# Local attention: half of the turned queries evicted by VectorE, and a new order of calls on every engine around the key transposes

## Chip, cores and metric

The kernel runs on all 8 cores of one Trainium2 chip. Each core computes 512 tokens of one of two sequences by itself; no data passes between cores. The time of a run is the device time of its slowest core, in microseconds (us). Engines are called PE (TensorE, matmul), PEld (its weight load), DVE (VectorE), ACT (ScalarE), POOL (GpSimd) and SP (SyncE, which issues DMAs).

## The reference

The reference is one block: a recurrent attention layer with a feed-forward part, and then six layers of local attention with a feed-forward part each. Only those six layers matter here:

```python
for i in range(DEPTH):                       # 6 layers, 16 heads of 64, window 32
    x = attn_layer(shift_tokens(x), Wqkv[i], q_scale[i], k_scale[i], Wo[i]) + x
    x = ffn_layer(shift_tokens(x), ln_g[i], ln_b[i], W1[i], b1[i], W2[i], b2[i]) + x
```
```python
def attn_layer(x, Wqkv, qs, ksc, Wo):
    ...
    q = l2norm(q) * qs
    k = l2norm(k) * ksc
    ...
    q = q * cos * scale + rotate_half(q) * sin * scale
    k = k * cos * inv + rotate_half(k) * sin * inv
    out = local_attention(q, k, v)
    ...
    return out @ Wo
```

In `local_attention` each window of 32 queries sees its own 32 keys and the 32 before them; the scores are scaled by 8, masked, put through a softmax and multiplied with the values. `ffn_layer` is a layer norm, a projection to two halves, one of them through gelu, their product, and a projection back.

## The kernel before

The six layers are one function, `windowed_layers`. A core works on a region of 768 tokens in tiles of 128 tokens; the later layers need fewer tiles, so there are N = 33 of them over all layers, 32 of which compute attention (`ATTENDS`). The feed-forward part takes two tiles at once. There are 17 such parts, 12 of them 256 tokens wide, the others 34 to 170; `WOVEN` says after which tile each is woven in (every second round, mostly).

Every engine has one loop over i, written out by hand, and its order is the order of the calls in that loop. Nothing else schedules: each call waits for semaphores at its head and counts one up at its end. One turn of the loop, a round, works on several tiles at once: in PE's round i the queries and keys of tile i + 2 are projected, those of tile i + 1 transposed and multiplied, and the probabilities of tile i transposed and multiplied with the values.

The life of one tile, with the engine and the names that the steps below use: `tokens` (POOL) copies the shifted input to xs. `queries` and `keys` (PE, L2008) project it to PSUM. `squares` (ACT) squares that, `square_sums` (DVE, L2332) sums it by head, `norms` (ACT, three small activations, L2159 to L2161) makes the inverse norm rn. `query_parts` and `key_parts` (DVE, L2291 to L2293) form the products with the rotary tables, which `table` (POOL, L1976) prepared; `add_q` and `add_k` (POOL, L1982 and L1986) add the two parts, in SBUF. `query_norm` and `key_norm` (DVE, L2309) multiply qr and kr by rn, in SBUF. `turn_q` and `turn_k` (PE, L2033) transpose qr into the PSUM banks S0 and kr into O0; `turned_q` (ACT, L2169, two activations, one for the even and one for the odd heads) and `turned_k` (ACT, L2181) evict them to qt and kt. `similar` (PE, L2058) computes the scores in two halves, `masked` (DVE, L2338) adds the mask, `from_maximum` (DVE, L2347 and L2348) subtracts the maximum, `softmax` (ACT, L2195) takes the exponential into pr, `sums` (DVE, L2355 and L2356) sums the rows and inverts the sums, `probabilities` (POOL, L1992) multiplies pr by them. `turn_p` (PE, L2070) transposes pr, `turned_p` (ACT, L2203) evicts it, `outputs` (PE, L2083) multiplies with the values, `mixed` (PE, L2093) with wo, and `add_output` (DVE, L2363) adds the result to the residual in xb. PSUM has eight banks, two each for projections, feed-forward, S0 and O0; S0 serves transposed queries, scores and values in turn, O0 transposed keys, transposed probabilities and outputs. So `turn_k` waits for `add_output` of two tiles earlier, and `turn_p` for the eviction `turned_k`.

The feed-forward part p runs as `ff_values` (ACT, from xb), `ff_sum` (PE), `ff_center` (DVE, L2369), `ff_squares` (ACT), `ff_sum` again, `ff_rstd` (ACT, with a table load), `ff_normed` (DVE, L2375, the scaling), `ff_shift` (ACT), three times `ff_in` (PE, L2112), `ff_gelu` (ACT, L2254) and `ff_hidden` (DVE, L2381), and at last `ff_out` (PE) and `ff_residual` (DVE, L2388), whose result `tokens` of the next layer reads.

## Time and profile before

| | us |
|---|---|
| median of 3 runs | 1561.83 |
| lowest and highest | 1560.95, 1562.02 |
| the profiled execution, its own time | 1559.37 |
| its span on the slowest core, 7 | 1557.6 |
| spans of the eight cores | 1546.0 to 1557.6 |

The span is the time from the first to the last instruction that the profiler saw on a core; the execution's own time has 1.8 us more around it. A timeline gives the start and the length of each instruction. "Idle before" is the time in which an engine stood ahead of an instruction, with the instruction that ended it behind an arrow. The granted clock is the mean share of TensorE's full clock of 2.4 GHz in a stretch; it has two levels, 1.0 and 0.5. Instructions on one engine overlap a little, so two of 1.21 us in a row may start 1.13 us apart.

### The profile page before, as it was taken

The numbers are of one execution on the slowest core, as the hardware profiler recorded it, in microseconds if no ns is written. First come the engines' busy times: TensorE is split into PE (matmuls) and PEld (weight loads), VectorE is DVE, ScalarE is ACT, GpSimd is POOL, SyncE is SP. The second block draws the span as 40 slices with busy tenths as digits, with TensorE's granted clock in tenths as the row PEclk, the third lists the DMA queues.
The fourth block names the chain that finished last, engine by engine and source line by source line (L and its number), as shares of the span: only waits on it lengthen the run. The fifth ranks groups of instructions, "written<-read, shape, count | busy, mean of one in ns | idle before, by whom it ended". The sixth has DMA issues, their size and how long they took to land. (4 is left out here: it accounts for less than half of the span.)

```text
span 1557.6 us, 54205 instructions; the slowest of 8 cores (1546.0 to 1557.6 us)
## 1 busy us (share of the span) xinstructions
PE 1211.5 (78%) x22822; PEld 894.8 (57%) x22822; DVE 1171.6 (75%) x2972; ACT 905.2 (58%) x1831; POOL 699.4 (45%) x678
## 2 busy tenths in 40 slices
PE   4145888888898889988754788888888888888875
PEld 2034666666676667766521466666566565666663
DVE  4578999889898988852234888887788888888861
ACT  4245555555566666642121577777667777777763
POOL 0326566666676767762101444343344443344420
PEclk8566878778788889887575899999999999999996
DMA  2200000000000000000023000030030030120000
GB/s 53 61 1 1 4 3 4 4 3 4 3 4 3 4 4 4 4 4 4 2 72 102 15 25 28 29 100 29 28 100 28 28 100 28 55 74 28 23 21 21
DMA packets 23363, 43.17 MB, mean 28 GB/s; under 512 B 4849, under 2 KB 15537, under 8 KB 22354
## 3 DMA queue, kind: packets, MB, share of 16 engines
q1 hardware_dynamic: 23122, 39.71, 8.8%
q8 instruction: 181, 2.97, 0.8%
q14 instruction: 60, 0.49, 0.1%
HBM read 22.27 MB, written 0.26 MB: 14 GB/s over the span
## 5 line engine op out<-in xcount | busy, mean ns | idle before, releaser
L2008 PE MATMUL ps<-layer_wqkv,xs 128*128 128x512 f32 x392 | 194.0, 619 | 22.1 <-POOL xs L1967 12.5
L1451 DVE TENSOR_TENSOR_SCAN ps<-small_consts,ps 128x64 f32<-128x64 f32 x512 | 149.8, 293 | 22.9 <-DVE rc_resets L1405 0.9
L538 POOL TENSOR_TENSOR rc_state_decayed<-rc_state,rc_p 128x256 f32<-128x256 f32 x128 | 91.8, 717 | 91.3 <-DVE rc_state L1466 90.1
L2058 PE MATMUL ps<-kt,qt 128*64 128x64 f32 x2048 | 83.4, 242 | 56.0 <-ACT kt L2181 56.0
L1992 POOL TENSOR_TENSOR pr<-pr,rs 128x1024 f32<-128x1024 f32 x32 | 60.9, 1902 | 141.8 <-DVE rs L2356 141.8
L1438 DVE TENSOR_TENSOR ps<-rc_thresholds,ps 128x60 f32<-128x60 f32 x512 | 112.8, 220 | 10.5
L1965 POOL COPY xs<-xa 64x160 f32<-64x160 f32 x33 | 10.2, 309 | 240.4 <-PE ps L2008 182.8
L2058 PEld LDWEIGHTS ps<-kt,qt 128*64 128x64 f32 x2048 | 75.2, 154 | 71.0 <-issue 71.0
L2008 PEld LDWEIGHTS ps<-layer_wqkv,xs 128*128 128x128 f32 x392 | 70.1, 196 | 79.0 <-issue 76.6
L2203 ACT ACTIVATE pt<-ps 64x512 f32<-64x512 f32 x128 | 75.6, 591 | 60.5 <-PE ps L2070 58.6
L780 PE MATMUL ps<-rc_ux,rc_kd_rows 32*64 32x128 f32 x1024 | 68.0, 337 | 27.4 <-DVE rc_ux L1460 25.2
L2154 ACT ACTIVATE squares<-ps 128x1024 f32<-128x1024 f32 x65 | 66.5, 1024 | 38.1 <-PE ps L2008 37.8
L1986 POOL TENSOR_TENSOR kr<-kr,k_parts 128x1024 f32<-128x1024 f32 x33 | 77.8, 2357 | 15.4 <-DVE k_parts L2293 13.0
L1982 POOL TENSOR_TENSOR qr<-qr,q_parts 128x1024 f32<-128x1024 f32 x32 | 77.3, 2415 | 14.1 <-DVE q_parts L2293 14.1
L2332 DVE TENSOR_REDUCE rn<-squares 128x16 f32<-128x1024 f32 x65 | 78.4, 1206 | 0.0
L1466 DVE TENSOR_TENSOR rc_state<-rc_state_decayed,ps 128x256 f32<-128x256 f32 x128 | 53.0, 414 | 31.8 <-PE ps L780 30.2
L2169 ACT ACTIVATE qt<-ps 64x1024 f32<-64x1024 f32 x64 | 65.3, 1020 | 19.8 <-PE ps L2033 18.4
L2083 PEld LDWEIGHTS ps<-pt,vs 128*64 128x64 f32 x2048 | 63.6, 140 | 18.8 <-ACT pt L2203 13.5
L2309 DVE TENSOR_TENSOR qr<-qr,rn 128x1024 f32<-128x1024 f32 x32 | 66.5, 2078 | 9.2 <-ACT rn L2161 9.2
L2083 PE MATMUL ps<-pt,vs 128*64 128x64 f32 x2048 | 68.1, 226 | 1.7 <-ACT pt L2203 1.7
L1460 DVE TENSOR_TENSOR rc_ux<-ps,small_consts 128x128 f32<-128x128 f32 x128 | 36.3, 283 | 41.7 <-PE ps L771 41.2
L2338 DVE TENSOR_TENSOR s<-ps,masks 128x512 f32<-128x512 f32 x64 | 43.0, 684 | 32.5 <-PE ps L2058 32.0
(321 smaller groups left out, 3544.6 us busy)
## 6 DMA issues: line engine op xcount, KB each, us to landing
vs<-vs SPq DMA_DIRECT2D x33, 384.0 KB, 3.5
layer_wqkv<-in_wqkv SPq DMA_DIRECT2D x6, 1536.0 KB, 9.2
vs<-vs SPq DMA_DIRECT2D x32, 128.0 KB, 3.6
layer_wo_pairs<-in_wo SPq DMA_DIRECT2D x6, 512.0 KB, 9.5
layer_w<-in_w SPq DMA_DIRECT2D x6, 341.0 KB, 7.5
layer_w<-in_w SPq DMA_DIRECT2D x6, 192.0 KB, 6.7
x_stream<-in_x SPq DMA_DIRECT2D x4, 256.0 KB, 5.9
gate_wff<-in_L_attn_Wff SPq DMA_DIRECT2D x3, 256.0 KB, 4.2
```

Source lines behind the costliest of these rows:

```text
L538: return pool.tensor_tensor(out, x, y, ALU.mult)
L780: ins = pe.matmul(ps[HALF[k // 2], DS + k % 2, 0:2 * DK], kdx[QUAD[k], par, t, :], ux[QUAD[k]].rearrange("p m v -> p (m v)"), start=True, ...
L1438: dve.tensor_tensor(at_link(k)[:, :, :, 1:], of_block, at_link(k)[:, :, :, 0:1].broadcast_to([P, 2, 2, NTH]), ALU.is_gt).then_inc(q["above ...
L1451: dve.tensor_tensor_scan(links[:, to:to + SCAN], s.ratios, links[:, link(k):link(k) + SCAN], 0.0, ALU.mult, ALU.add).then_inc(q["resets"], 1)
L1982: pool.tensor_tensor(qr[:], qr[:], t2[:], ALU.add).then_inc(q["q_added"], 1)
L1986: pool.tensor_tensor(kr[:], kr[:], t3[:], ALU.add).then_inc(q["k_added"], 1)
L2008: ins = pe.matmul(ps[:, bank0 + m, :], xs[:, j % 2, HALO:HALO + TILE], wqkv[:, l % 2, col + 512 * m:col + 512 * m + 512], start=True, stop ...
L2058: ins = pe.matmul(ps[HALF[k], S0 + f, 64 * m:64 * m + 64], qt[:, m, n, :], kt[:, m, WIN * n:WIN * n + 2 * WIN], start=True, stop=True)
L2083: ins = pe.matmul(ps[HALF[e], O0 + k, 64 * m:64 * m + 64], vs[:, j % 2, 1 - k, DH * (2 * m + e):DH * (2 * m + e) + DH], pt[:, m, 2 * k + e ...
L2154: act.activation(sq[:, k, :], two(QK0), ACT.Square).then_inc(q[("q_squared", "k_squared")[k]], 1)
L2203: act.activation(pt[HALF[f], 4 * h:4 * h + 4, :, f, :].rearrange("p m n i -> p (m n) i"), ps[HALF[f], O0 + h, :].rearrange("p (n i) -> p n ...
L2332: dve.tensor_reduce(dst, heads(sq[:, k, :]), AX_X, ALU.add).then_inc(q["ssq"], 1)
```

## The change

`turned_q` on ACT keeps the even heads (partitions 0 to 63). The odd heads (partitions 64 to 127) are copied from PSUM by a new `turned_q` on DVE, with a semaphore of its own, `qt_in_odd`; the scores wait for both. `outputs` on PE and `from_maximum` on DVE are split into their halves, so that other calls can stand between them. The four loops run over more turns (from -5 to N + 3), in which calls for tiles that don't exist do nothing, and their calls stand in a new order. POOL's loop begins at another call, but its calls follow each other as before.

```diff
                 pool.wait_ge(q["tabs_in"], 32)
-                for i in range(-1, N + 2):
-                    tile(add_q, i - 1)
-                    tile(tokens, i)
-                    tile(add_k, i - 1)
+                for i in range(FIRST, LAST):
                     tile(probabilities, i - 2)
                     tile(table, i + 1)
+                    tile(add_q, i)
+                    tile(tokens, i + 1)
+                    tile(add_k, i)
...
                     if f == 0:
-                        pe.wait_ge(q["qt_in"], 2 * before(j) + 2)
+                        pe.wait_ge(q["qt_in"], before(j) + 1)
+                        pe.wait_ge(q["qt_in_odd"], before(j) + 1)
                         pe.wait_ge(q["kt_in"], j + 1)
...
-                def outputs(j):
+                def outputs(j, k):
                     if not ATTENDS[j]:
                         return
-                    pe.wait_ge(q["pt_in"], 4 * before(j) + 4)
-                    pe.wait_ge(q["v_in"], j + 1)
-                    pe.wait_ge(q["v_shifted"], 32 * j + 16)
-                    for k in range(2):
...
+                    if k == 0:
+                        pe.wait_ge(q["pt_in"], 4 * before(j) + 4)
+                        pe.wait_ge(q["v_in"], j + 1)
+                        pe.wait_ge(q["v_shifted"], 32 * j + 16)
+                    for m in range(PAIRS):
+                        for e in range(2):
...
                 pe.wait_ge(q["cleared"], 1)
-                for i in range(-2, N + 1):
+                for i in range(FIRST, LAST):
                     tile(queries, i + 2)
-                    ff(ff_sum, i, 0)
+                    tile(mixed, i - 1)
                     tile(turn_q, i + 1)
                     tile(turn_k, i + 1)
+                    ff(ff_sum, i, 0)
+                    tile(turn_p, i, 1)
                     ff(ff_sum, i, 1)
+                    tile(turn_p, i, 0)
                     tile(similar, i + 1, 0)
-                    tile(turn_p, i, 1)
                     tile(similar, i + 1, 1)
                     ff(ff_in, i, 0)
-                    tile(turn_p, i, 0)
                     tile(keys, i + 2)
                     ff(ff_in, i, 1)
-                    tile(outputs, i)
+                    tile(outputs, i, 0)
                     ff(ff_in, i, 2)
                     tile(values, i + 1)
                     ff(ff_out, i)
-                    tile(mixed, i)
+                    tile(outputs, i, 1)
...
@@ -2165,9 +2169,8 @@
                         return
                     past(act, "sim", 2 * before(j))
                     act.wait_ge(q["q_t"], before(j) + 1)
-                    for e in range(2):
-                        act.activation(qt[HALF[e], :, :, WIN * e:WIN * e + WIN].rearrange("p m w i -> p (m w) i"),
-                                       two(S0)[HALF[e]].rearrange("p (n i) -> p n i", i=WIN), ACT.Copy).then_inc(q["qt_in"], 1)
+                    act.activation(qt[HALF[0], :, :, 0:WIN].rearrange("p m w i -> p (m w) i"),
+                                   two(S0)[HALF[0]].rearrange("p (n i) -> p n i", i=WIN), ACT.Copy).then_inc(q["qt_in"], 1)
...
-                for i in range(-2, N + 1):
+                for i in range(FIRST, LAST):
+                    ff(ff_shift, i - 1)
+                    tile(turned_p, i - 1, 1)
+                    ff(ff_gelu, i - 1, 0)
+                    tile(turned_p, i - 1, 0)
+                    ff(ff_gelu, i - 1, 1)
+                    tile(squares, i + 1, 1)
+                    ff(ff_gelu, i - 1, 2)
+                    tile(key_halo, i + 1)
+                    tile(softmax, i, 0)
+                    tile(outputs, i - 1, 0)
                     tile(softmax, i, 1)
+                    tile(outputs, i - 1, 1)
+                    tile(norms, i + 1)
+                    tile(values, i)
+                    tile(squares, i + 2, 0)
                     ff(ff_values, i)
-                    tile(squares, i + 2, 0)
+                    tile(turned_k, i + 1)
                     ff(ff_squares, i)
                     tile(turned_q, i + 1)
-                    tile(turned_k, i + 1)
                     ff(ff_rstd, i)
-                    ff(ff_shift, i)
-                    tile(turned_p, i, 1)
-                    ff(ff_gelu, i, 0)
-                    tile(turned_p, i, 0)
-                    ff(ff_gelu, i, 1)
-                    tile(squares, i + 2, 1)
-                    tile(outputs, i, 0)
-                    ff(ff_gelu, i, 2)
-                    tile(outputs, i, 1)
-                    tile(values, i + 1)
-                    tile(softmax, i + 1, 0)
-                    tile(norms, i + 2)
-                    tile(key_halo, i + 2)
...
-                def from_maximum(j):
+                def from_maximum(j, f):
...
+                def turned_q(j):
+                    if not ATTENDS[j]:
+                        return
+                    past(dve, "sim", 2 * before(j))
+                    dve.wait_ge(q["q_t"], before(j) + 1)
+                    dve.tensor_copy(qt[HALF[1], :, :, WIN:2 * WIN].rearrange("p m w i -> p (m w) i"),
+                                    two(S0)[HALF[1]].rearrange("p (n i) -> p n i", i=WIN)).then_inc(q["qt_in_odd"], 1)
...
-                for i in range(-2, N + 2):
+                for i in range(FIRST, LAST):
+                    tile(sums, i)
+                    tile(query_norm, i + 1)
+                    tile(key_norm, i + 1)
                     tile(add_output, i - 1)
-                    tile(query_norm, i + 1)
+                    tile(turned_q, i + 1)
                     ff(ff_center, i)
-                    tile(key_norm, i + 1)
-                    tile(sums, i)
                     tile(query_parts, i + 2)
                     ff(ff_normed, i)
                     tile(square_sums, i + 2, 0)
                     tile(masked, i + 1, 0)
                     tile(masked, i + 1, 1)
                     ff(ff_hidden, i, 0)
-                    tile(from_maximum, i + 1)
+                    tile(from_maximum, i + 1, 0)
                     ff(ff_hidden, i, 1)
+                    tile(from_maximum, i + 1, 1)
+                    ff(ff_hidden, i, 2)
                     tile(key_parts, i + 2)
-                    ff(ff_hidden, i, 2)
+                    ff(ff_residual, i)
                     tile(square_sums, i + 2, 1)
-                    ff(ff_residual, i)
```

What this moves, in rows of the compiled programs. First VectorE, in the first layer, a round with a feed-forward part of 256 tokens. L2309 is the norm of queries and of keys, L2355 and L2356 are the row sums, L2363 the add to xb. Before:

```order
L2363 TENSOR_TENSOR xb<-xa,ps 128x128
L2309 TENSOR_TENSOR qr<-qr,rn 128x1024
L2369 SCALAR_TENSOR_TENSOR ff_values<-ps,ff_values 128x256
L2309 TENSOR_TENSOR kr<-kr,rn 128x1024
L2355 TENSOR_REDUCE rs<-pr 128x16
L2356 RECIPROCAL rs<-rs 128x16
L2291 TENSOR_TENSOR qr<-ps,tab 128x1024
```

VectorE at the same place now; L2312 is the norms, L2365 and L2366 the row sums, L2373 the add, L2358 the new copy:

```order
L2365 TENSOR_REDUCE rs<-pr 128x16
L2366 RECIPROCAL rs<-rs 128x16
L2312 TENSOR_TENSOR qr<-qr,rn 128x1024
L2312 TENSOR_TENSOR kr<-kr,rn 128x1024
L2373 TENSOR_TENSOR xb<-xa,ps 128x128
L2358 COPY qt<-ps 64x32x32
L2379 SCALAR_TENSOR_TENSOR ff_values<-ps,ff_values 128x256
L2294 TENSOR_TENSOR qr<-ps,tab 128x1024
```

The row sums went from behind both norms to ahead of them, the add to xb from ahead of them to behind them, and the copy is new.

ScalarE in such a round, from the first read of xb to the first evictions of probabilities (pt). Before:

```order
L2221 ACTIVATE ff_values<-xb 64x256
L2225 ACTIVATE ff_values<-xb,core_columns 64x1
L2227 ACTIVATE ff_values<-xb 64x255
L2154 ACTIVATE squares<-ps 128x1024
L2239 ACTIVATE ff_factors<-ff_values 128x256
L2169 ACTIVATE qt<-ps 64x32x32 x2
L2181 ACTIVATE kt<-ps 128x8x128
L2244 ACTIVATE ff_factors<-ps 128x256
L2245 ACTIVATE ff_factors<-ff_factors 128x256
```

ScalarE at the same place now:

```order
L2191 ACTIVATE vs<-ps 128x1024
L2158 ACTIVATE squares<-ps 128x1024
L2224 ACTIVATE ff_values<-xb 64x256
L2228 ACTIVATE ff_values<-xb,core_columns 64x1
L2230 ACTIVATE ff_values<-xb 64x255
L2184 ACTIVATE kt<-ps 128x8x128
L2242 ACTIVATE ff_factors<-ff_values 128x256
L2172 ACTIVATE qt<-ps 64x32x32
L2247 ACTIVATE ff_factors<-ps 128x256
L2248 ACTIVATE ff_factors<-ff_factors 128x256
```

The key eviction (kt) stands ahead of the query eviction (qt), which is one instruction instead of two, and the read of xb stands behind the squares.

TensorE in a plain round. Before, with L2033 the transposes of queries and keys, L2058 the scores and L2070 the transposes of probabilities:

```order
L2008 MATMUL ps<-layer_wqkv,xs 128x512 x2
L2033 MATMUL ps<-small_consts,qr 128x128 x8
L2033 MATMUL ps<-small_consts,kr 128x128 x8
L2058 MATMUL ps<-kt,qt 64x64 x16
L2070 MATMUL ps<-small_consts,pr 128x128 x4
L2058 MATMUL ps<-kt,qt 64x64 x16
L2070 MATMUL ps<-small_consts,pr 128x128 x4
```

TensorE at the same place now:

```order
L2010 MATMUL ps<-layer_wqkv,xs 128x512 x2
L2096 MATMUL ps<-ot,layer_wo_pairs 128x128 x8
L2035 MATMUL ps<-small_consts,qr 128x128 x8
L2035 MATMUL ps<-small_consts,kr 128x128 x8
L2073 MATMUL ps<-small_consts,pr 128x128 x8
L2061 MATMUL ps<-kt,qt 64x64 x32
```

The product with wo (L2096) moved in ahead of the transposes, and all transposes of the probabilities stand ahead of the scores.

## Rows read from the trace of the kernel before

**Rows 1.** The page's first line: the span of the profiled execution.
```profile
span 1557.6 us, 54205 instructions; the slowest of 8 cores (1546.0 to 1557.6 us)
```

**Rows 2.** Chain that ended last, 850 to 1550 us: shares by line.
```profile
by line: PE ps L2008 16.1%; issue 11.2%; PE ps L2058 11.0%; PE ps L2083 9.1%; PE ps L2112 6.2%; ACT qt L2169 6.0%; DVE qr L2309 5.8%; PE ps L2070 5.7%; ACT kt L2181 4.6%; PE ps L2033 3.5%; ACT pr L2195 2.6%; PE ps L2093 2.3%; PE ps L2120 1.
```

**Rows 3.** Windows: length, busy PE, PEld, DVE, ACT, POOL; granted clock, DMA share, GB/s.
```profile
957.26:977.30 20.04, 18.90 (x200) 13.98 (x200) 17.16 (x26) 15.99 (x26) 8.27 (x7) 1.00 0.10 28
977.30:997.75 20.45, 16.76 (x183) 11.92 (x182) 16.12 (x22) 13.91 (x23) 8.08 (x7) 0.92 0.09 27
1298.70:1320.48 21.78, 19.04 (x200) 14.05 (x200) 18.89 (x25) 16.16 (x26) 8.27 (x7) 1.00 0.09 26
1320.48:1339.48 19.00, 15.32 (x183) 10.74 (x182) 16.12 (x21) 13.74 (x22) 8.09 (x7) 1.00 0.10 29
1258.79:1278.04 19.25, 16.74 (x200) 12.72 (x200) 16.67 (x25) 15.93 (x26) 8.10 (x7) 1.00 0.45 144
```

**Rows 4.** VectorE timeline: a query norm, the centring, the last key norm.
```profile
993.78 2.07 DVE L2309 TENSOR_TENSOR qr<-qr,rn 128x1024 f32<-128x1024 f32 x1 [0.42 <-ACT rn L2161]
996.19 0.42 DVE L2369 SCALAR_TENSOR_TENSOR ff_values<-ps,ff_values 128x256 f32<-128x256 f32 x1 [0.34 <-PE ps L2101]
...
1502.12 1.21 DVE L2309 TENSOR_TENSOR kr<-kr,rn 128x1024 f32<-128x1024 f32 x1
```

**Rows 5.** VectorE by shape, before the layers: an eviction (count, busy, mean ns, idle).
```profile
L1813 DVE COPY gf_up<-ps 128x1432 f32<-128x1432 f32 x2 | 3.3, 1638 | 0.0
```

**Rows 6.** GpSimd timeline: probabilities; later additions and tables (start, length).
```profile
860.58 1.71 POOL L1976 TENSOR_TENSOR tab<-rotary_tables,layer_qk_scales 128x256 f32<-128x256 f32 x1
...
978.80 1.90 POOL L1992 TENSOR_TENSOR pr<-pr,rs 128x1024 f32<-128x1024 f32 x1 [3.72 <-DVE rs L2356]
...
1109.86 2.36 POOL L1986 TENSOR_TENSOR kr<-kr,k_parts 128x1024 f32<-128x1024 f32 x1
1112.18 1.71 POOL L1976 TENSOR_TENSOR tab<-rotary_tables,layer_qk_scales 128x256 f32<-128x256 f32 x1
1117.38 2.37 POOL L1982 TENSOR_TENSOR qr<-qr,q_parts 128x1024 f32<-128x1024 f32 x1 [3.49 <-DVE q_parts L2293]
```

**Rows 7.** VectorE timeline beside those GpSimd instructions.
```profile
860.36 1.35 DVE L2309 TENSOR_TENSOR qr<-qr,rn 128x1024 f32<-128x1024 f32 x1 [1.10 <-ACT rn L2161]
861.63 1.74 DVE L2309 TENSOR_TENSOR kr<-kr,rn 128x1024 f32<-128x1024 f32 x1
...
1110.72 2.58 DVE L2309 TENSOR_TENSOR qr<-qr,rn 128x1024 f32<-128x1024 f32 x1
...
1113.56 1.41 DVE L2309 TENSOR_TENSOR kr<-kr,rn 128x1024 f32<-128x1024 f32 x1
...
1118.48 1.55 DVE L2375 TENSOR_TENSOR ff_values<-ff_values,ff_factors 128x256 f32<-128x256 f32 x1 [1.18 <-ACT ff_factors L2245]
```

**Rows 8.** ScalarE timeline of a round with a wide feed-forward part.
```profile
956.64 2.06 ACT L2169 ACTIVATE qt<-ps 64x1024 f32<-64x1024 f32 x2
958.72 1.03 ACT L2181 ACTIVATE kt<-ps 128x1024 f32<-128x1024 f32 x1
959.64 0.38 ACT L2244 ACTIVATE ff_factors<-ps 128x256 f32<-128x256 f32 x1
960.06 0.42 ACT L2245 ACTIVATE ff_factors<-ff_factors 128x256 f32<-128x256 f32 x1
960.49 1.28 ACT L2246 ACT_TABLE_LOAD   x1
961.79 0.60 ACT L2234 ACTIVATE ff_values<-ff_values,layer_vectors 128x256 f32<-128x256 f32 x1
...
963.89 0.48 ACT L2254 ACTIVATE gel<-ps,layer_vectors 128x256 f32<-128x256 f32 x1 [0.40 <-PE ps L2112]
```

**Rows 9.** TensorE timeline: key transposes, first scores, second scores.
```profile
977.45 1.06 PE L2033 MATMUL ps<-small_consts,kr 128*128 128x128 f32 x8
980.73 1.20 PE L2058 MATMUL ps<-kt,qt 128*64 128x64 f32 x32 [2.22 <-ACT kt L2181]
...
982.91 1.98 PE L2058 MATMUL ps<-kt,qt 128*64 128x64 f32 x32
```

22 lines of the change are left out of this document (10 added, 12 removed).

## The prediction, made before the changed kernel ran

> **What bounds the kernel now.** The page puts the span at 1557.6 us [rows 1], on core 7, the slowest. The change touches only the six windowed layers, which run from about 842 us to the end. Over that part I read the chain that ended last: no single line has more than 16.1%, and the chain hops between TensorE, ScalarE and VectorE within each round [rows 2]. A round is one turn of the software-pipelined loop, over one tile of 128 tokens. I measure it from the end of one key norm (the multiplication of kr by rn on VectorE) to the end of the next. There are 33 key norms, the first ending at 861.63 + 1.74 = 863.37 us [rows 7], the last at 1502.12 + 1.21 = 1503.33 us [rows 4], so 32 rounds in 639.96 us, 20.0 us each.
>
> Next, the windows of single rounds [rows 3]. In a plain round (no feed-forward part woven in) VectorE is busy 16.12 of 20.45 us and TensorE 16.76; in one with a 256 wide feed-forward part VectorE has 17.16 and TensorE 18.90 of 20.04 us. So no engine is full, but the two have little slack, and what decides is who waits for whom. Two things stand out. The scores start 2.22 us late behind the eviction of the keys [rows 9]: three ScalarE evictions of 1.02, 1.02 and 1.03 us in a row [rows 8], and that is what the change attacks. And the query norm on VectorE takes 2.07 us in one round [rows 4] where the same shape takes 1.21 us in the key norm; the reason is the next paragraph.
>
> **A lock between VectorE and GpSimd.** At 1110.72 VectorE's query norm comes while GpSimd's addition to kr of 1109.86 runs; that ends at 1112.22, and the norm ends at 1113.30, that is 1.08 us later [rows 6, 7]. It did not share, it waited. GpSimd's table of 1112.18 was queued behind that addition, had to let the norm pass, and took 1.71 us. Then the key norm of 1113.56 had to wait for the table: it ends 1.08 us after the table's end at 1113.89. The same exchange shows at 860.36 to 863.37: the query norm holds GpSimd's table back, the key norm is queued right behind the query norm, and still the table goes first (ends 862.29) and the key norm ends 1.08 us after it [rows 6, 7]. So these instructions exclude one another, and when one ends, the other engine's waiting one goes next. The feed-forward scaling of 1118.48 (1.55 us, 0.42 free of it) is a third victim, of the addition at 1117.38.
>
> The Trainium skill ("SBUF — State Buffer", Who interferes with whom) says that a VectorE instruction with two SBUF inputs and a GpSimd instruction that reads SBUF exclude each other, that the one issued first holds the shared ports to its end, and that one with at most one SBUF input stays free of it. By that the new query eviction, whose only input is in PSUM, pays nothing here, and the two norms pay; the trace agrees for the norms (the three cases above).
>
> **The change part by part.** (1) One of ScalarE's two query evictions (1.02 us) goes, and VectorE gets a copy of the same half. The nearest VectorE row is an eviction of 1432 columns in 1.64 us [rows 5]; for 1024 that is 1.64 x 1024 / 1432 = 1.17 us. Ends: 1.02 (ScalarE's time) and 1.64. I take 1.1 us from start to start, all of it on VectorE's own queue.
> (2) The key eviction is now ahead of the query eviction, and the two transposes of the probabilities fill TensorE's wait for both. After the key norm: add to xb 0.2, signal 0.15, key transposes 1.06, key eviction 1.03, query half 1.0, signal 0.15, so the first scores can start 3.7 us after the key norm's end, where they now start 980.73 - 977.30 = 3.4 us after it. The transposes of the probabilities lie inside that. The second scores end near 6.0 us. VectorE comes to them after its copy, query products and square sums at 4.7 us, so it waits about 0.7 us in all.
> (3) The row sums of the softmax move from behind the key norm to ahead of the query norm. Their own time is merely moved. But their end releases GpSimd's multiplication of the probabilities (1.90 us [rows 6]), which reads SBUF. Before, it ran beside the query products, which read PSUM, and cost nothing. Now it falls on the two norms: the query norm is already going or goes first, GpSimd takes its turn at the boundary, and the key norm waits for it. I price this at 1.9 us a round, on VectorE's queue, with everything behind it (the add to xb, the key transposes, the copy). Ends: 0, and 1.90 + 0.73 if a table slipped in as well.
> (4) The mix with wo moves behind the next query projection, where it covers the norms. Its result is now needed by the add to xb just behind the key norm, and TensorE has done it by then: no cost. The square sums stand behind the feed-forward residual, with about 0.1 us.
> (5) In rounds with a feed-forward part, its first read of xb now starts only after that round's key norm. From there: ScalarE's copies 1.0 and TensorE's sums 0.7 (estimates, from the 0.38 to 0.60 us of like rows [rows 8]), centring 0.4 [rows 4], squares 0.4, query half 1.0, logarithm and exponential 0.38 + 0.42, table load 1.28, shift 0.60, first product 1.1, gelu 0.48 [rows 8], with signals 8.5 us after the key norm; VectorE would be there at 7.5. Waits on VectorE: centring 0.9, hidden parts 1.0, 0.9 and 0.5, 3.3 us in all.
>
> **The sum.** Plain round: VectorE's 16.12 us, less the 0.94 us the query norm stood blocked (2.07 less the 1.13 from start to start) and less the centring's 0.35, is 14.8; plus copy 1.1, lock 1.9, waits 0.7: 18.5 us. Wide round: 17.16 less 0.4 of blocking plus the centring is 17.1; plus 1.1, 1.9 and 3.3: 23.4 us. Narrow feed-forward round (16.67 us busy in the window at 1258.79, less 0.9 us of blocking, as in the plain round): 15.8 + 1.1 + 1.9 + 2.7 = 21.5 us. In six wide rounds of layers 2 to 4 the next round's tokens wait for the residual: now 21.78 against 20.04 us [rows 3]. They lose part of their cover, as only half of the outputs' products stands behind the feed-forward's last one; I add 1.0 us (ends 0 and the present 1.7): 24.4 us. With one filling round of 15.5, 16 plain, 5 narrow, 4 wide and 6 late wide rounds: 15.5 + 296 + 107.5 + 93.6 + 146.4 = 659.0 us, against 640.0 now: +19.0 us.
>
> To that comes TensorE's clock. Of two plain rounds the one at a granted clock of 0.92, which is partly the lower level of 1.2 GHz, lasts 20.45 us, the one at 1.00 (2.4 GHz) 19.00 [rows 3]: 1.45 us. There the engine had stood 2.22 us before the scores, and the second scores took 1.98 us [rows 9]. In the new order it stands some 2 us before the key transposes and 1.2 us behind them (the key eviction of 1.03 us and its signals), in every plain round. I take 10 of the rounds at the lower level, 14.5 us; the ends are 0 and 25 rounds, 36 us. Fill and drain of the layers keep their chain: 0, give or take 3 us. Sum: 19.0 + 14.5 = 33.5 us. The profiled execution took 1559.37 us (span 1557.6 and 1.8 around it), so 1592.9; it lies 2.46 us under the median, 1561.83, so 1595.3 us is the forecast.
>
> **The rivals.** *The ports change hands without a loss* (this ends on the faster side): if the key norm, queued right behind the query norm, keeps GpSimd out, or the probabilities' product is over before the norms, part (3) costs nothing. 31 rounds by 1.9 us less give 33.5 - 58.9 = -25.4, so 1536 us. It decides at once: any round in which the key norm takes 1.2 us. Against it stand both exchanges in rows 6 and 7. *The scaling loses the race*: in the new order the feed-forward scaling is ready some 4.8 us after the key norm and GpSimd's addition to qr at 4.9 us. If GpSimd is first, it holds 2.37 us [rows 6], 2.0 us more in each of the ten wide rounds: 1595 + 20 = 1615 us. The margin of 0.1 us is less than I can place. *The clock holds*: 1595 - 14.5 = 1581 us. *The clock falls in nearly every round*: 1595 + 21.5 = 1617 us; for it speaks that the idle stretches around the key transposes are longer than now. A last one, *the waits of (5) vanish* because the queue ahead is late anyway: 15 x 1.5 us less, 1573 us.
>
> The Trainium skill ("VectorE: DVE Perf Modes", Two Vector instructions with no wait between them) has a VectorE instruction that starts in another quadrant than the last output start only when all before it are done. The copy writes from partition 64, so it and its follower would lose the overlap of some 0.08 us each, 5 us over the kernel. No row of this trace shows such a case, and the sum leaves it out.
>
> **How the numbers follow.** Forecast 1595 us: 0.42. Race lost, 1615: 0.17. Clock holds, 1581: 0.09; waits vanish, 1573: 0.07. Clock low in most rounds, 1617: 0.08. Ports without loss, 1536: 0.17. All but the last are slower, save 0.04 where the savings of two add up to no change: slower 0.79, same 0.04, faster 0.17; within 0.2% is about what a measurement of this kernel can't tell from no change. The range is 1548 to 1628: below lies most of the last rival, above a race lost and a low clock together, with some 0.17 outside.
>
> **What the profile after would show.** Right if: the key norm on VectorE is recorded near 3 us in nearly every round, with GpSimd's probabilities inside it; the first scores no longer wait for the key eviction but for the queries; TensorE's longest idle is before the key transposes; a plain round lasts 18.5 and a wide one 23.4 us; the copy takes 1.2 us. Wrong if: key norms of 1.2 us (then the faster rival holds), or wide rounds near 20 us (then (5) is overpriced), or plain rounds well above 20 us at a clock of 1.00 (then a chain is missing here). A scaling of 2.5 us or more says that the race was lost.

## The result, and the profile after

| | before | after |
|---|---|---|
| median, us | 1561.92 | 1582.30 |
| lowest and highest of 4 runs, us | 1560.95, 1593.69 | 1580.79, 1588.73 |
| profiled execution, own time | 1559.37 | 1580.79 |
| its span on the slowest core | 1557.6 | 1579.0 |

The ratio is 1.014, with a 95% interval of 1.0106 to 1.0175: the change makes the kernel slower by 20.4 us. Some executions of every kernel, here the one of 1593.69 us, run in a slower state; the ratios, and the times given as measured below, leave these out. The forecast was 1595 us, in a range from 1548 to 1628. Sign and mechanism held; the forecast is 12.7 us too high. Two terms behind it missed by more than that, in opposite directions, so that it came this close is partly luck.

The page of the kernel after, its first lines and the chain of work that ended last:

```profile
span 1579.0 us, 54236 instructions; the slowest of 8 cores (1568.8 to 1579.0 us)
## 1 busy us (share of the span) xinstructions
PE 1227.6 (78%) x22822; PEld 909.4 (58%) x22822; DVE 1241.6 (79%) x3004; ACT 867.6 (55%) x1799; POOL 756.6 (48%) x678
...
PE 19%; DVE 14%; issue 9%; ACT 5%; DMA 0%; POOL 0%; DVEq 0%; ACTq 0%; SPq 0%; POOLq 0%
```

The same line of the page before:

```profile
PE 26%; ACT 10%; issue 5%; DVE 4%; POOL 1%; DMA 0%; POOLq 0%; ACTq 0%; DVEq 0%; SPq 0%
```

VectorE's share of the chain rises from 4% to 14%, while TensorE falls from 26% to 19% and ScalarE from 10% to 5%. The windows of single rounds show the same thing more plainly. They are a plain round, a wide one, a narrow one (136 wide), a plain round at a low clock and a late wide round, with the columns of [rows 3] (length, then busy time of PE, PEld, DVE, ACT and POOL, then the granted clock):

```profile
989.14:1007.18 18.04, 14.77 (x180) 10.52 (x180) 17.72 (x22) 10.56 (x17) 10.07 (x8) 1.00 0.10 30
1007.18:1029.86 22.68, 19.61 (x202) 14.43 (x202) 20.05 (x28) 16.96 (x28) 10.13 (x8) 1.00 0.12 29
1047.91:1068.55 20.64, 17.42 (x202) 13.38 (x202) 19.32 (x27) 15.94 (x28) 10.06 (x8) 1.00 0.10 27
1144.81:1166.05 21.24, 18.13 (x180) 13.50 (x180) 17.63 (x21) 10.64 (x17) 10.05 (x8) 0.79 0.48 155
1317.68:1341.28 23.60, 19.84 (x202) 14.44 (x202) 20.92 (x28) 17.22 (x29) 10.16 (x8) 1.00 0.08 24
```

In the plain round of [rows 3] at a clock of 1.00, VectorE was busy for 16.12 of 19.00 us. Now it is busy for 17.72 of 18.04, so it has no gaps left and its queue alone sets the length of a plain round. TensorE has 14.77 us of work there. An undisturbed plain round is in fact 0.96 us shorter than before. The time goes in the wide rounds (22.68 against 20.04 us, late ones 23.60 against 21.78) and in rounds at a low clock.

Why VectorE is so full is seen around its norms. Its timeline, and under it GpSimd's:

```profile
984.97 0.26 DVE L2366 RECIPROCAL rs<-rs 128x16 f32<-128x16 f32 x1
985.14 1.16 DVE L2312 TENSOR_TENSOR qr<-qr,rn 128x1024 f32<-128x1024 f32 x1
986.22 2.92 DVE L2312 TENSOR_TENSOR kr<-kr,rn 128x1024 f32<-128x1024 f32 x1
989.07 0.28 DVE L2373 TENSOR_TENSOR xb<-xa,ps 128x128 f32<-128x128 f32 x1
989.37 1.23 DVE L2358 COPY qt<-ps 64x1024 f32<-64x1024 f32 x1
990.63 1.23 DVE L2294 TENSOR_TENSOR qr<-ps,tab 128x1024 f32<-128x1024 f32 x1
```
```profile
985.31 2.75 POOL L1994 TENSOR_TENSOR pr<-pr,rs 128x1024 f32<-128x1024 f32 x1 [0.51 <-DVE rs L2366]
988.02 1.71 POOL L1978 TENSOR_TENSOR tab<-rotary_tables,layer_qk_scales 128x256 f32<-128x256 f32 x1
```

The inversion of the row sums (984.97) releases GpSimd's product of the probabilities. The product starts at 985.31, while the query norm is going. It waits for the norm's end at 986.30 and then takes its turn. The key norm, queued right behind the query norm, is not let in: the product ends at 988.06 and the key norm at 989.14, 1.08 us later. The table of 988.02 in turn waits for the key norm. This is the exchange of [rows 6, 7], now in 30 of the 32 rounds; in the two others, around the one tile that computes no attention, the key norm takes 1.16 and 1.75 us. By shape, over the layers (count, busy time, mean ns of one, idle time before):

```profile
L2312 DVE TENSOR_TENSOR kr<-kr,rn 128x1024 f32<-128x1024 f32 x33 | 92.3, 2796 | 0.0
L1994 POOL TENSOR_TENSOR pr<-pr,rs 128x1024 f32<-128x1024 f32 x31 | 87.9, 2834 | 4.1 <-DVE rs L2366 4.0
...
L2312 DVE TENSOR_TENSOR qr<-qr,rn 128x1024 f32<-128x1024 f32 x31 | 44.2, 1427 | 1.2 <-ACT rn L2165 1.2
...
L2035 PE MATMUL ps<-small_consts,kr 128*128 128x128 f32 x256 | 37.3, 293 | 56.9 <-DVE xb L2373 52.6 <-DVE kr L2312 3.8 <-issue 0.4
```

The last of these lines shows where TensorE stands: 56.9 us before the key transposes. TensorE in the same plain round, which answers to [rows 9]:

```profile
986.58 1.04 PE L2035 MATMUL ps<-small_consts,qr 128*128 128x128 f32 x8
989.45 1.06 PE L2035 MATMUL ps<-small_consts,kr 128*128 128x128 f32 x8 [1.83 <-DVE xb L2373]
991.73 1.06 PE L2073 MATMUL ps<-small_consts,pr 128*128 128x128 f32 x8 [1.22 <-issue]
992.73 2.08 PE L2061 MATMUL ps<-kt,qt 128*64 128x64 f32 x64
```

The scores no longer wait behind the key eviction, as was meant. The 2.22 us that stood there [rows 9] have become 1.83 us before the key transposes and 1.22 us behind them. At a low clock, in the round that starts at 1144.81, the same instructions are:

```profile
1144.96 1.94 PE L2035 MATMUL ps<-small_consts,kr 128*128 128x128 f32 x8 [1.77 <-DVE kr L2312]
1148.12 1.94 PE L2073 MATMUL ps<-small_consts,pr 128*128 128x128 f32 x8 [1.22 <-issue]
1149.99 3.68 PE L2061 MATMUL ps<-kt,qt 128*64 128x64 f32 x64
```

The clock (0.79 on average) is at its lower level from the key transposes on, right behind the stand: 1.94 us instead of 1.06, then 1.94 again, and 3.68 instead of 2.08. VectorE waits for these scores, and the round is 3.20 us longer than 18.04. Three of the nine plain rounds at a low clock begin it like this. In the six others the key transposes still take 1.06 us, and the transposes of the probabilities, behind the second stand of 1.22 us, are the first to take longer (1.73 to 1.94 us).

### The profile page after: what moved, and what is told of

Read it like the earlier page. It is cut to its first block and busy times, and to the rows that moved or that the text cites. A ratio compares the mean times of both kernels' runs of the same rounds, so it can differ in the third digit from the quotient of the medians.

```text
span 1579.0 us, 54236 instructions; the slowest of 8 cores (1568.8 to 1579.0 us)
## 1 busy us (share of the span) xinstructions
PE 1227.6 (78%) x22822; PEld 909.4 (58%) x22822; DVE 1241.6 (79%) x3004; ACT 867.6 (55%) x1799; POOL 756.6 (48%) x678
## 5 line engine op out<-in xcount | busy, mean ns | idle before, releaser
L1994 POOL TENSOR_TENSOR pr<-pr,rs 128x1024 f32<-128x1024 f32 x32 | 89.8, 2805 | 24.5 <-DVE rs L2366 24.3
L2312 DVE TENSOR_TENSOR kr<-kr,rn 128x1024 f32<-128x1024 f32 x33 | 92.3, 2796 | 0.0
L1978 POOL TENSOR_TENSOR tab<-rotary_tables,layer_qk_scales 128x256 f32<-128x256 f32 x33 | 53.3, 1615 | 78.0 <-DMA masks<-in_masks 77.9
L2035 PE MATMUL ps<-small_consts,kr 128*128 128x128 f32 x264 | 39.2, 297 | 58.8 <-DVE xb L2373 54.5
L2086 PE MATMUL ps<-pt,vs 128*64 128x64 f32 x2048 | 73.5, 225 | 2.6 <-ACT pt L2206 2.6
L2184 ACT ACTIVATE kt<-ps 128x1024 f32<-128x1024 f32 x33 | 33.8, 1025 | 74.8 <-PE ps L2035 74.8
```

Source lines behind the costliest of these rows:

```text
L1994: pool.tensor_tensor(prh, prh, rs[:].unsqueeze(2).broadcast_to([P, 2 * PAIRS, 64]), ALU.mult)\
L2086: ins = pe.matmul(ps[HALF[e], O0 + k, 64 * m:64 * m + 64], vs[:, j % 2, 1 - k, DH * (2 * m + e):DH * (2 * m + e) + DH], pt[:, m, 2 * k + e ...
L2312: return dve.tensor_tensor(heads(dst[:]), heads(dst[:]), rn[:, norm:norm + HEADS].unsqueeze(2).broadcast_to([P, HEADS, DH]), ALU.mult)
```

## The experiments

Each kernel was run beside the kernel before on the same chip. "Sum of rounds" is the time from the end of the first key norm to the end of the last in the profiled execution, that is 32 rounds; the columns behind it are undisturbed rounds, at a clock of 1.00. The sum is the better measure of the part that was changed: the first key norm ends between 855.2 and 864.8 us, depending on the execution, though the parts of the kernel ahead of the six layers are the same in all.

| kernel | ratio to before, 95% | sum of rounds | plain | wide | late wide |
|---|---|---|---|---|---|
| before | 1 | 640.0 | 19.00 | 20.04 | 21.78 |
| after | 1.0140 (1.0106 to 1.0175) | 665.1 | 18.04 | 22.68 | 23.60 |
| a_small_prob | 0.9623 (0.9569 to 0.9677) | 607.1 | 16.36 | 20.99 | 21.92 |
| a_sums_back | 0.9962 (0.9925 to 0.9999) | 637.1 | 17.40 | 21.86 | 22.95 |
| a_split | 0.9656 (0.9631 to 0.9682) | 585.6 | 16.33 | 20.88 | 21.90 |
| b_sums_first | 1.0661 (1.0619 to 1.0702) | 748.9 | none | none | none |
| b_copy_only | 1.0137 (1.0084 to 1.0189) | 670.2 | 19.46 | 21.21 | 22.95 |
| a_all_on_act | 1.0284 (1.0232 to 1.0336) | 702.7 | 18.94 | 24.24 | 25.35 |
| a_race_off | 1.0242 (1.0188 to 1.0295) | 692.0 | 18.04 | none | 23.60 |
| a_mid_race | 1.0013 (0.9987 to 1.0040) | 646.0 | 17.68 | 22.15 | 23.24 |
| a_back_race | 0.9986 (0.9958 to 1.0014) | 633.6 | 17.41 | 21.85 | 22.95 |
| a_turn_twice | 1.0013 (0.9984 to 1.0042) | 643.9 | 18.04 | 22.67 | 23.60 |
| a_add_early | 1.0111 (1.0066 to 1.0155) | 673.6 | 17.88 | 22.51 | 23.45 |
| a_add_early_sum | 1.0200 (1.0123 to 1.0278) | 681.4 | 17.88 | 23.66 | 24.59 |

### Is it the lock, and what does it cost?

**a_small_prob**, GpSimd's product cut to one column in 64:

```diff
-                        prh = pr[:].rearrange("p m f j -> p (m f) j")
-                        pool.tensor_tensor(prh, prh, rs[:].unsqueeze(2).broadcast_to([P, 2 * PAIRS, 64]), ALU.mult)\
+                        prh = pr[:].rearrange("p m f j -> p (m f) j")[:, :, 0:1]
+                        pool.tensor_tensor(prh, prh, rs[:].unsqueeze(2), ALU.mult)\
```

> The changed kernel, order untouched, but GpSimd multiplies only one of 64 columns of each head's probabilities (the rest stays unnormalised; that work is left out). Lock theory: with nothing of 1.9 us waiting for the ports, the key norm falls to about 1.2 to 1.3 us and the time by 1.7 us in each of 31 rounds, to about 1529 us, although VectorE's order is the slow one. Rival (the early row sums themselves cost the time): unchanged, 1575 to 1585 us.

Measured: 1508.06 us. The key norm takes 1.22 to 1.25 us in 30 of the 32 rounds:

```profile
979.91 1.24 DVE L2312 TENSOR_TENSOR kr<-kr,rn 128x1024 f32<-128x1024 f32 x1
```
```profile
978.86 1.22 POOL L1994 TENSOR_TENSOR pr<-pr,rs 128x16 f32<-128x16 f32 x1
```

An undisturbed plain round lasts 16.36 us, 1.68 less than 18.04, and a wide one 20.99, 1.69 less. A shorter product also lets its transposes start earlier, but in the kernel after these did not wait for it: they start at 991.73, right behind the key eviction, and the product had ended at 988.06. So the lock is shown, at 1.7 us a round. The gain is larger than the expected 53 us: in the profiled executions 21 of the 32 rounds ran at a clock of 1.00, where 15 did in the kernel after.

**a_sums_back**, the row sums behind the norms again:

```diff
-                    tile(sums, i)
                     tile(query_norm, i + 1)
                     tile(key_norm, i + 1)
                     tile(add_output, i - 1)
+                    tile(sums, i)
                     tile(turned_q, i + 1)
```

> The changed kernel with one call of VectorE moved: per round it does query norm, key norm, add to xb, row sums, copy, instead of row sums, query norm, key norm, add, copy. Lock theory: the probabilities' product on GpSimd now falls beside the copy and the query products, which read PSUM, so the key norm is recorded at 1.2 instead of 2.92 us in every round, and 31 rounds lose 1.7 us each: 1582 - 53 = about 1529 us, faster than both kernels. Rival (the lock's time is only shifted, the rounds are set by the later read of xb and the copy): 1575 to 1590 us.

Measured: 1562.4 us. The key norm is free (1.21 us), but only 0.64 of the 1.7 us arrive in a plain round. Two waits are new, here at the turn from a plain round to a late wide one, on VectorE and on TensorE:

```profile
1335.65 1.52 DVE L2312 TENSOR_TENSOR qr<-qr,rn 128x1024 f32<-128x1024 f32 x1 [1.09 <-ACT rn L2165]
```
```profile
1341.95 0.66 PE L2073 MATMUL ps<-small_consts,pr 128*128 128x128 f32 x4 [1.82 <-POOL pr L1994]
```

With nothing between the square sums and the query norm, VectorE stands 1.09 us for ScalarE's rn, which is what its queue lost of the 1.7 us. In the kernel after, the row sums (1.21 us) fill that gap. And the product, released later, keeps TensorE waiting. The expectation saw neither.

**a_split** draws the conclusion. The sums stay where they cover the wait for rn, and only their inversion, which releases GpSimd, moves behind the norms:

```diff
                         own(dve.tensor_reduce(rs[:], pr[:].rearrange("p m f j -> p (m f) j"), AX_X, ALU.add))
+
+                def inverted(j):
+                    if ATTENDS[j]:
                         dve.reciprocal(rs[:], rs[:]).then_inc(q["sums"], 1)
...
                     tile(add_output, i - 1)
+                    tile(inverted, i)
                     tile(turned_q, i + 1)
```

> The changed kernel with the row sums still ahead of the query norm, but their inversion (0.25 us), whose end releases GpSimd's multiplication of the probabilities, behind the addition to xb. Putting the sums back behind the norms had freed the key norm (1.21 us) but gave back some of it: VectorE then stood 1.09 us before the query norm, and TensorE 1.64 to 2.14 us before the probabilities' transposes. Theory (the sums ahead of the norms hide the wait for rn, and only the moment of the release makes the lock): key norm 1.2 us, no wait before the query norm, plain round 16.4 us, late wide round 22.0 us, as with the small product, and the ratio to the kernel before 0.965 to 0.975. Rival (the waits only move: the product, released later, keeps TensorE waiting about 1 us before the transposes): plain 17.4 us, ratio 0.99.

Measured: 1508.0 us, ratio 0.9656, 3.4% faster than the kernel before. It is the whole computation, so it beats both kernels. A plain and a late wide round by windows:

```profile
1379.53:1395.86 16.33, 14.77 (x181) 10.51 (x180) 16.16 (x22) 10.56 (x17) 8.15 (x7) 1.00 0.07 19
1395.86:1417.77 21.91, 19.67 (x203) 14.44 (x202) 19.45 (x28) 17.07 (x28) 8.31 (x7) 1.00 0.13 36
```

VectorE, GpSimd and TensorE at the start of the second:

```profile
1394.65 1.21 DVE L2312 TENSOR_TENSOR kr<-kr,rn 128x1024 f32<-128x1024 f32 x1
1395.79 0.28 DVE L2376 TENSOR_TENSOR xb<-xa,ps 128x128 f32<-128x128 f32 x1
1395.98 0.24 DVE L2369 RECIPROCAL rs<-rs 128x16 f32<-128x16 f32 x1
1396.25 1.23 DVE L2358 COPY qt<-ps 64x1024 f32<-64x1024 f32 x1
```
```profile
1396.30 1.90 POOL L1994 TENSOR_TENSOR pr<-pr,rs 128x1024 f32<-128x1024 f32 x1 [2.66 <-DVE rs L2369]
```
```profile
1396.16 1.06 PE L2035 MATMUL ps<-small_consts,kr 128*128 128x128 f32 x8 [0.23 <-DVE xb L2376]
1397.06 0.63 PE L2104 MATMUL ps<-ff_values,ones 128*128 128x256 f32 x2
1398.45 0.63 PE L2073 MATMUL ps<-small_consts,pr 128*128 128x128 f32 x4 [0.75 <-POOL pr L1994]
```

The product (1396.30) now runs beside the copy and the query products, which read PSUM, in its free 1.90 us. The key norm takes 1.21 us, and TensorE stands 0.23 us before the key transposes. The clock is 1.00 in 30 of the 32 rounds. The whole loss of the change, and more, hung on the place of one instruction of 0.25 us: the rounds sum to 79.5 us less than in the kernel after, some 51 us of it the lock (30 rounds by 1.7) and most of the rest the clock. The lock is not gone altogether. At the end of this round GpSimd's addition to kr ends at 1415.55 us, and the query norm of 1414.37, which takes 1.2 us alone, takes 2.26 us and ends 1.08 us after it.

**b_sums_first**, the other way round: in the kernel before, only the row sums moved, to the head of the round, ahead of `add_output` and the norms.

```diff
                 for i in range(-2, N + 2):
+                    tile(sums, i)
                     tile(add_output, i - 1)
...
                     tile(key_norm, i + 1)
-                    tile(sums, i)
```

> The kernel before with one call of VectorE moved: row sums at the head of the round, ahead of the add to xb and both norms; nothing else changes. Lock theory: the key norm grows from 1.2 to nearly 3 us here too; the early row sums fill a wait of about 1.4 us before the query norm, so the net is +0.5 to +1.9 us a round, 1577 to 1620 us. Rival (the lock matters only together with the rest of the new order): 1555 to 1565 us.

Measured: 1674.58 us, far more than the lock. In the old order the softmax is late, and VectorE stands for it, at times 2.68 us:

```profile
1019.85 1.22 DVE L2355 TENSOR_REDUCE rs<-pr 128x16 f32<-128x1024 f32 x1 [2.68 <-ACT pr L2195]
```

So moving the sums forward costs more as long as ScalarE's order stays the old one; which of ScalarE's moves makes it affordable was not tested. This kernel doesn't isolate the lock, but it shows that the parts of the change cannot be priced one at a time.

### What is the copy worth?

**a_all_on_act**, both halves of the queries on ScalarE again, no copy on VectorE, the rest as after:

```diff
-                    act.activation(qt[HALF[0], :, :, 0:WIN].rearrange("p m w i -> p (m w) i"),
-                                   two(S0)[HALF[0]].rearrange("p (n i) -> p n i", i=WIN), ACT.Copy).then_inc(q["qt_in"], 1)
+                    for e in range(2):
+                        act.activation(qt[HALF[e], :, :, WIN * e:WIN * e + WIN].rearrange("p m w i -> p (m w) i"),
+                                       two(S0)[HALF[e]].rearrange("p (n i) -> p n i", i=WIN), ACT.Copy).then_inc(q["qt_in"], 1)
```

> The changed kernel with both halves of the queries evicted by ScalarE again and no copy on VectorE. By my layout of a round the scores then start about 1.0 us later and VectorE waits for them with the 1.1 us that it gained, so 31 rounds lose about 0.9 us: near 1610 us. Rival (VectorE is the bound engine and the copy is plain extra load on it): 31 x 1.1 us less, near 1548 us.

Measured: 1614.7 us. A plain round is 0.90 us longer, since the scores wait for the second half of the queries:

```profile
990.05 2.08 PE L2060 MATMUL ps<-kt,qt 128*64 128x64 f32 x64 [0.84 <-ACT qt L2172]
```

A wide round is 1.56 us longer (24.24 against 22.68). There VectorE, without the copy, is early for the scaling and loses it to GpSimd's addition: it takes 1.57 us, where it took 0.42.

**b_copy_only**, the kernel before with the copy alone, behind the key norm on VectorE:

```diff
                     tile(key_norm, i + 1)
+                    tile(turned_q, i + 1)
                     tile(sums, i)
```

> The kernel before with the one part that the change's name tells: the odd half of the queries is copied by VectorE, right behind the key norm, and ScalarE evicts the even half, then the keys. No other call moves. The keys' eviction ends about 1.0 us earlier in each round, VectorE has 1.13 us more ahead of the scores. By my layout of a round the two cancel in plain rounds and VectorE's load wins in feed-forward ones: ratio 1.00 to 1.02. Rival (the scores' wait of 2.2 us is what the kernel suffers from): ratio 0.98 or less.

Measured: 1584.04 us, as slow as the whole change. The wait before the scores shrinks from 2.22 us [rows 9] to 1.26. But the copy stands ahead of the row sums, so the product comes later and TensorE waits 1.36 us for it between the scores:

```profile
980.43 1.15 PE L2059 MATMUL ps<-kt,qt 128*64 128x64 f32 x32 [1.26 <-ACT kt L2181]
982.94 0.66 PE L2071 MATMUL ps<-small_consts,pr 128*128 128x128 f32 x4 [1.36 <-POOL pr L1992]
```

Plain rounds last 19.46 instead of 19.00 us, late wide ones 22.95 instead of 21.78, and in the second half several rounds ran at a clock of 0.77 to 0.85. The copy is thus a cost in the old order and a gain of 0.9 us in a plain round of the new.

### The race of the scaling

In the kernel after, the scaling lost against GpSimd's addition in 5 of 17 feed-forward parts, each in a round at a clock below 1.00, for instance:

```profile
925.25 2.19 DVE L2385 TENSOR_TENSOR ff_values<-ff_values,ff_factors 128x170 f32<-128x170 f32 x1 [0.44 <-ACT ff_factors L2248]
```

**a_race_off** makes GpSimd's addition to qr wait for the scaling:

```diff
                         pool.wait_ge(q["q_parts"], before(j) + 1)
+                        if j - 2 in WOVEN:
+                            pool.wait_ge(q["scaled"], WOVEN[j - 2] + 1)
```

> The changed kernel; in the rounds with a feed-forward part GpSimd's addition to qr waits also until VectorE's scaling is done, so the scaling can't lose the ports to it. In the changed kernel's trace the scaling is 2.2 to 2.4 us long in five of 17 rounds. Race theory: those five shorten by about 2 us each, the scaling is below 0.5 us everywhere, and the kernel gains about 10 us (ratio to before near 1.007 instead of 1.014). Rival (the lost time is absorbed by waits behind it): no gain, ratio 1.012 to 1.016.

Measured: 1598.9 us, slower, a miss for both. No scaling is blocked any more, but there was less to win than 10 us. Undisturbed rounds, in which the race was not lost, are the same to 0.01 us (18.04 and 23.60). Of the five others, the round with the 170 wide part takes 23.36 us where it took 23.35, the next wide one 23.51 against 24.76, and those with 102 and 68 take 21.59 against 22.50 and 21.44 against 22.33, though at a slightly lower clock (0.81 against 0.85). That is about 3 us in four rounds; the fifth ran at too different a clock to compare (0.82 against 0.92). The extra time is the clock's, 0.803 on the slowest core against 0.834: late wide rounds at 0.81 take 25.46 us. Why the clock was lower in this kernel stays open. **a_mid_race** and **a_back_race** add the same wait to the orders query norm, sums, key norm and query norm, key norm, addition, sums.

> The changed kernel with the row sums between the query norm and the key norm, and with the race for the scaling taken away. The key norm is then queued when the row sums end, a signal's length before GpSimd can start on the probabilities, so it should get the ports: key norm 1.2 us. Lock theory: 1.7 us a round less than the changed kernel, but VectorE stands 1.1 us for the norms as with the row sums last, so -0.6 x 31 - 10 = about -28 us, ratio 0.995. Compared with row sums behind the add, the probabilities come earlier, which saves TensorE its wait of 1.8 to 2.1 us for them, worth 0 to 1 us a round where the scores are late: ratio 0.975 to 0.995. If GpSimd wins at that boundary too: key norm 2.9 us and ratio above 1.01.

> The changed kernel with the row sums behind the add to xb (as in the first experiment) and with the race for the scaling taken away. First experiment's ratio was 0.996; in its trace the scaling stands up to 2.35 us behind GpSimd. If that adds as it should, 5 to 10 us less: ratio 0.990. Rival: unchanged, 0.996.

Measured: 1565.6 and 1561.5 us. The second has the same undisturbed rounds as a_sums_back (17.41 and 22.95 against 17.40 and 22.95), and the ratios (0.9986 and 0.9962) have intervals that overlap, so no gain is shown there. In the first the key norm is recorded at 1.16 us. It starts right behind the inversion that releases the product (0.17 us after its start), and so before the product, which now takes the delay:

```profile
1330.62 0.25 DVE L2368 RECIPROCAL rs<-rs 128x16 f32<-128x16 f32 x1
1330.79 1.16 DVE L2314 TENSOR_TENSOR kr<-kr,rn 128x1024 f32<-128x1024 f32 x1
```
```profile
1330.95 2.75 POOL L1996 TENSOR_TENSOR pr<-pr,rs 128x1024 f32<-128x1024 f32 x1 [2.58 <-DVE rs L2368]
```

That confirms the rule of the lock from the other side: it matters which instruction is already going when the product is released. The wait for rn ahead of the query norm (1.10 us) had been expected. Still the result is 1.00 instead of 0.975 to 0.995: a plain round is 0.36 us shorter than in the kernel after, not 0.6, as the query norm now takes 1.53 us behind GpSimd's addition to kr, and the race, priced at 10 us, was worth about 3 in the kernel after.

### The clock

**a_turn_twice** lets TensorE transpose the queries twice over, so that it works through part of its stand before the key transposes:

```diff
                         pe.wait_ge(q["rotq"], before(j) + 1)
+                        turned(qr, S0)
                         turned(qr, S0).then_inc(q["q_t"], 1)
```

> The changed kernel with the transposes of the queries done twice over (the second pass writes the same values to the same place), so that TensorE works about 1 us more of the 1.8 us in which it stood before the key transposes. Theory (the stand before the key transposes is what the granted clock falls behind, and the slowed plain rounds lose 1.4 to 3.2 us by it): plain rounds at a clock of 1.00 nearly throughout, 18.04 us each, 10 to 17 us less than the changed kernel, ratio to before 1.002 to 1.007. Rival (the clock falls for another reason, such as the whole round's share of work, or the extra work itself draws it down): as the changed kernel or slower, ratio 1.013 to 1.02.

Measured: 1566.0 us, 1.3% less than the kernel after by the ratios to before, for work that computes nothing. The stand is 0.95 to 1.06 us instead of 1.83 to 1.94:

```profile
1000.08 1.06 PE L2035 MATMUL ps<-small_consts,kr 128*128 128x128 f32 x8 [1.06 <-DVE xb L2374]
```

Plain rounds at a clock below 1.00 that last over 19 us are down from nine, of 19.39 to 21.24 us, to four, of 19.38 to 19.59. Undisturbed rounds are unchanged, and in the profiled execution the mean clock is higher on all eight cores (0.856 to 0.868 against 0.834 to 0.849). So the stands around the key transposes have a part in the fall of the clock, and filling the first of them gives most of it back. They don't decide it alone: the undisturbed plain rounds of the kernel after have the same two stands, of 1.83 and 1.22 us, at a clock of 1.00 throughout.

### Where the feed-forward part starts

**a_add_early** puts the addition to xb between the norms, which lets the feed-forward part read xb earlier:

```diff
                     tile(query_norm, i + 1)
-                    tile(key_norm, i + 1)
                     tile(add_output, i - 1)
+                    tile(key_norm, i + 1)
```

> The changed kernel with the addition to xb between the query norm and the key norm, 2.9 us earlier, so that the feed-forward part starts that much earlier; the row sums stay first and the key norm stays locked. It measures part (5) of the prediction. Theory: the waits of VectorE for the feed-forward part in its rounds (0.93 + 0.25 + 0.70 + 0.37 us in a wide one) go, key norm still 2.9 us, plain 18.0 us, wide 20.5 to 21.5 us instead of 22.7, late wide 22.5 us, ratio to before 0.995 to 1.003. Rival (those waits only stand ahead of others, or late wide rounds end on the feed-forward's outputs): wide rounds as they are, ratio 1.01 to 1.015.

Measured: 1579.7 us. The key norm is recorded at 2.15 to 2.28 us, not 2.9, as it now starts later, behind the addition. Undisturbed wide rounds are 22.51 us, only 0.17 less than 22.68. VectorE's four waits in them are 0.42, 1.01, 0.70 and 0.37 us, just as in the kernel after. The time of xb is not what these waits hang on. **a_add_early_sum** moves the part's first sum ahead of the key transposes as well:

```diff
                     tile(turn_q, i + 1)
+                    ff(ff_sum, i, 0)
                     tile(turn_k, i + 1)
-                    ff(ff_sum, i, 0)
```

> The kernel with the early addition to xb, and besides that the feed-forward part's first sum ahead of the key transposes on TensorE. The early addition alone left VectorE's waits in a wide round as they were (centring 0.42, hidden parts 1.01, 0.70 and 0.37 us), though the feed-forward part could read xb some 3 us earlier. Theory (not xb sets the start, but the place of that sum behind the key transposes, which wait for the key norm): the centring's wait goes and what hangs on it moves forward by as much, so that a wide round takes 22.1 us instead of 22.51 at a clock of 1.00, and a late wide one 23.1 us instead of 23.45; the three waits for the gelu stay between 0.3 and 1.0 us each. Rival (ScalarE's queue, the key eviction ahead of the squares, sets the start): the centring's wait goes but comes back ahead of the hidden parts, wide rounds 22.5 us. Plain rounds 17.88 us by either; ratio to before 1.00 to 1.02 by either, since it hangs on the clock.

Measured: 1593.12 us, and undisturbed wide rounds of 23.66 us, 1.15 more. The centring's wait is gone, and the wait of the first hidden part falls from 1.01 to 0.24 us. But VectorE is now early for the scaling, waits for it, and loses the race there:

```profile
954.77 0.42 DVE L2379 SCALAR_TENSOR_TENSOR ff_values<-ps,ff_values 128x256 f32<-128x256 f32 x1
...
957.91 2.33 DVE L2385 TENSOR_TENSOR ff_values<-ff_values,ff_factors 128x256 f32<-128x256 f32 x1 [0.39 <-ACT ff_factors L2248]
```

0.39 us of waiting and 1.91 of blocking (2.33 less 0.42) stand against 0.42 and 0.77 saved: +1.11, close to the measured 1.15. The rival had the first half of this, that the wait comes back further on; neither had the race. It shows that the race can cost over 1 us a round where VectorE comes early to the scaling, as the prediction's second rival had it; the kernel after is in that place only in its five rounds at a low clock.

## Why the prediction was right, and where it was off

**The lock, part (3): right.** It was priced at 1.9 us a round. The key norm takes 2.92 instead of 1.21 us, and a_small_prob gives back 1.68 to 1.69, so 1.7 is the measured value: over the 30 rounds in which it shows, 51 us instead of 59. The Trainium skill ("SBUF — State Buffer", Who interferes with whom) calls the ports that the two engines share an exclusive lock, and has the order of issue decide who blocks. The trace agrees (1.08 us from the product's end to the norm's), and in the rounds shown each boundary goes to the other engine's waiting instruction.

**The copy, part (1): undersized.** Taken at 1.1 us from start to start, it is 1.26 us (989.37 to 990.63), and it starts 0.30 us after the addition to xb, where the row sums start 0.20 us after it in a_sums_back (1338.43 against 1338.23). So it costs 1.36 us a round. The Trainium skill ("VectorE: DVE Perf Modes", Two Vector instructions with no wait between them) has an instruction in another quadrant wait until all before it are done. By that both boundaries lose their overlap, and the trace agrees with some 0.1 us at each, which the sum had left out.

**The start of the scores, part (2): right in place, its wait oversized.** Predicted 3.7 us after the key norm's end, measured 992.73 - 989.14 = 3.59. The second scores were put at 6.0 us and end at 994.81 - 989.14 = 5.67, so VectorE's wait of 0.7 us is hardly there: its gaps in that round are 18.04 - 17.72 = 0.32 us in all. That is why an undisturbed plain round takes 18.04 and not 18.5 us. **The mix with wo, part (4):** no wait for it before the addition in a plain round, as said.

**The waits of the feed-forward part, part (5): right places, too large, and the wrong cause.** In a wide round on VectorE:

```profile
1009.05 0.42 DVE L2379 SCALAR_TENSOR_TENSOR ff_values<-ps,ff_values 128x256 f32<-128x256 f32 x1 [0.41 <-PE ps L2104]
...
1015.53 0.48 DVE L2391 SCALAR_TENSOR_TENSOR hid<-ps,layer_vectors,gel 128x256 f32<-128x256 f32 x1 [1.01 <-ACT gel L2257]
...
1018.03 0.48 DVE L2391 SCALAR_TENSOR_TENSOR hid<-ps,layer_vectors,gel 128x256 f32<-128x256 f32 x1 [0.70 <-ACT gel L2257]
...
1020.21 0.48 DVE L2391 SCALAR_TENSOR_TENSOR hid<-ps,layer_vectors,gel 85x256 f32<-85x256 f32 x1 [0.37 <-ACT gel L2257]
```

That is 0.41, 1.01, 0.70 and 0.37, together 2.49 us, where 0.9, 1.0, 0.9 and 0.5 were predicted. They were laid to the late reading of xb, and a_add_early refutes that. The first, and 0.77 us of the second, hang on the place of the sum behind the key transposes (a_add_early_sum removes them). The two last stayed at 0.70 and 0.37 in every order looked at, also in a_split (0.70 and 0.38). They lie inside the feed-forward part, behind ScalarE's gelu, which itself waits for TensorE's products; no run changed that chain. The 1.0 us added for late wide rounds was right: 23.60 less 22.68 is 0.92.

**The sum by rounds.** Lengths in us, and in the last column the five contributions to the measured sum:

| kind (count) | predicted | after, undisturbed | measured total |
|---|---|---|---|
| filling (1) | 15.5 | 17.5 (at clock 0.96) | 17.5 |
| plain (16) | 18.5 | 18.04 | 306.1 |
| narrow (5) | 21.5 | 20.64 (136 wide) | 110.0 |
| wide (4) | 23.4 | 22.68 | 89.9 |
| late wide (6) | 24.4 | 23.60 | 141.6 |

The measured total is 665.1 us. The prediction had 659.0 and 14.5 for the clock, 673.5: 8.4 too much. The other 3.7 us by which the profiled execution fell short of its forecast (1592.9 less 1580.79 is 12.1) lie ahead of the first key norm and behind the last (spans +21.4 us, rounds +25.1), which were put at 0, give or take 3 us. One round was missed outright: the filling one has a key norm of 2.92 us too, and took 17.5 instead of 15.5 us.

**The clock: right in cause, half its size.** Predicted ten rounds at 1.45 us. Set against the undisturbed rounds of a_turn_twice, nine plain rounds are longer by 1.35 to 3.36 us, 20 us in all, and five with a feed-forward part by 0.7 to 2.2 us, some 8 us, about 3 of it by lost races. That is 28 us where 14.5 were taken, with undisturbed rounds of 637 instead of 659 us. So each of the two terms was wrong by 14 to 22 us, and their errors mostly cancelled, which is luck. Both factors of the clock's term were too small. There were fourteen such rounds and not ten, and they cost 2.0 us each (lost races included) and not 1.45: that price came from a round at 0.92 [rows 3], and eight of the fourteen ran at 0.79 to 0.85. The 22 us lie in rounds of all kinds, which were shorter than predicted: some 10 us in the plain ones, 4 in the narrow, 6 in the wide and 5 in the late wide ones, less the 2 us of the filling one.

**The rivals.** Ports without loss: refuted by the key norms of 2.92 us. The race: lost in 5 parts of 17, only where the clock had fallen, and worth from nothing to 1.25 us each, not 2.0. Clock holds: refuted. Clock low in nearly every round: refuted in the profiled execution, where 15 of the 32 rounds ran at 1.00. In a_race_off 27 of 32 rounds ran lower, so it can come close to that. The waits of (5) vanish: refuted, 2.49 us of them are there.
